# Later slots for three VectorE side operations in a selective-scan kernel

**Profiler page.** The page is one execution under the profiler, slowest core; times in us unless marked ns, Lnnn a source line. Parts: engine busy times, 40 slices in busy tenths (PEclk is TensorE's granted clock), DMA queues, the critical chain, the costliest instruction groups (busy, mean ns, idle before and its releaser), DMA issues.

```text
span 19616.2 us, 195521 instructions
## 1 busy us (share of the span) xinstructions
PE 15286.7 (78%) x32306; PEld 5654.1 (29%) x32306; DVE 17704.0 (90%) x20130; ACT 12301.4 (63%) x16084; POOL 12803.1 (65%) x13777
## 2 busy tenths in 40 slices
PE   2777878787878787878787878787878787878787
PEld 1332222222222222222222222222222222222222
DVE  8888999999999999999999999999999999999998
ACT  0114666666666666666666666666666666666666
POOL 0004777777777777777777777777777777777776
PEclk9988888888888888888888888888888888888888
DMA  4335777777777777777777777777777777777777
GB/s 169 113 113 191 255 258 255 258 255 258 255 258 255 259 254 259 255 259 255 259 255 259 255 258 255 258 256 258 255 258 256 257 256 258 256 258 256 258 255 236
DMA packets 1353745, 4807.92 MB, mean 245 GB/s; under 512 B 157016, under 2 KB 157536, under 8 KB 1337312
## 3 DMA queue, kind: packets, MB, share of 16 engines
q1 hardware_dynamic: 1256416, 4572.24, 69.5%
q10 hardware_dynamic: 79872, 168.09, 2.8%
q0 software_dynamic: 17408, 67.11, 0.9%
HBM read 4571.69 MB, written 167.77 MB: 242 GB/s over the span
## 4 chain that ended last, share of the span: by engine, by line
PE 28%; DVE 26%; ACT 22%; issue 20%; DVEq 1%; ACTq 1%; DMA 0%; SPq 0%; POOL 0%; POOLq 0%
PE PS L820 14%; DVE arena L1090 13%; ACT arena L610 5%; DVE PS L1081 4%; PE PS L817 4%; DVE arena L1013 4%; PE PS L791 3%; PE PS L800 2%; PE PS L808 2%; ACT L580 2%; ACT wlog L550 1%; ACT arena L580 1%; ACT vab L536 1%; ACT vab L541 1%; ACT wlog L546 1%
## 5 line engine op out<-in xcount | busy, mean ns | idle before, releaser
L383 POOL TENSOR_TENSOR arena<-arena 128x512 f32<-128x512 f32 x8192 | 10603.4, 1296 | 2997.2 <-DVE arena L1090 2793.1
L1090 DVE TENSOR_TENSOR_SCAN arena<-arena,init,PS 128x512 f32<-128x512 f32 x8192 | 10410.4, 1271 | 0.0
L820 PE MATMUL PS<-arena,ident 128*128 128x512 f32 x16384 | 8490.5, 652 | 668.6 <-POOL arena L383 651.2
L610 ACT ACTIVATE arena<-dt,aneg 128x512 f32<-128x512 f32 x8192 | 5645.1, 715 | 3156.8 <-DVE arena L1090 3046.4
L1081 DVE TENSOR_TENSOR PS<-arena,PS 128x512 f32<-128x512 f32 x8192 | 5552.7, 678 | 115.8 <-DVE PS L1057 106.8
L820 PEld LDWEIGHTS PS<-arena,ident 128*128 128x128 f32 x16384 | 3246.8, 207 | 5816.5 <-issue 3432.7
L791 PE MATMUL PS<-yn,wfc 64*128 64x512 f32 x2048 | 1494.8, 1116 | 1611.7 <-DVE dt L1051 1301.5
L377 POOL TENSOR_TENSOR init<-arena,keepc 128x2 f32<-128x2 f32 x4096 | 789.2, 193 | 1822.5 <-DVE arena L1090 1821.6
L817 PE MATMUL PS<-xc,dgd 128*128 128x512 f32 x1024 | 941.8, 1018 | 1051.8 <-DVE yz L1098 1051.8
L748 PE MATMUL PS<-xn,wconv 128*128 128x512 f32 x2048 | 994.0, 607 | 276.0 <-ACT vab L520 276.0
L707 PE MATMUL PS<-arena,dgw 128*128 128x512 f32 x2048 | 940.5, 620 | 313.9 <-DVE dgw L999 169.7
(11 more groups left out here) (152 smaller groups left out, 13726.7 us busy)
## 6 DMA issues: line engine op xcount, KB each, us to landing
arena<-bc_scratch SPq DMA_DIRECT2D x8192, 512.0 KB, 4.8
xn<-xn ACTq DMA_DIRECT2D x512, 128.5 KB, 2.4
arena<-in_x SPq DMA_DIRECT2D x64, 1024.0 KB, 4.8
x_scratch<-arena POOLq DMA_DIRECT2D x64, 1024.0 KB, 4.6
xl<-x_scratch ACTq DMA_DIRECT2D x128, 512.0 KB, 6.3
arena<-x_scratch SPq DMA_DIRECT2D x128, 512.0 KB, 5.2
out_y<-fin SPq DMA_DIRECT2D x128, 512.0 KB, 5.6
arena<-in_x SPq DMA_DIRECT2D x48, 1152.0 KB, 5.0
```

Of the source, the lines that this page charges most:

```text
L383: pool.tensor_tensor(prod[:, r, :], hst[:, r, :], crep[:, q % RING, :], ALU.mult).then_inc(q_prod, 1)
L610: act.activation(decay[:, q % DEEP, :], dt[:, j, c * T:(c + 1) * T], ACT.Exp, scale=aneg[:, n:n + 1]).then_inc(q_exp, 1)
L820: pe.matmul(PS[:, Y_BANK, :], ident[:, :], prod[:, q % DEEP, :], start=False, stop=(n == NS - 1), skip_group_check=True).then_inc(q_sum, 1)
L1090: dve.tensor_tensor_scan(hst[:, q % DEEP, :], decay[:, q % DEEP, :], PS[:, drive_bank(q), :], init[:, q:q + 1], ALU.mult, ALU.add).then_in ...
```

**Starting point.**

| what | value |
|---|---|
| time, median of 3 | 19618.22 us (19617.45 to 19618.71) |
| profiled execution: its time, its span | 19617.87 us, 19616.2 us |
| VectorE (DVE) busy | 17704.0 us, 90% |
| TensorE (PE) busy | 15286.7 us, 78% |
| GpSimd (POOL) busy | 12803.1 us, 65% |
| ScalarE (ACT) busy | 12301.4 us, 63% |
| scan L1090, idle time before it | 0.0 us |
| mean granted TensorE clock | 0.858 |
| DMA, from 5000 to 10000 us | 0.77 of the engines, 256 GB/s |

**Task.**

```python
x = x + L0(_gn(x))
x = x + L1(_gn(x))
# L1: x_norm = layernorm over 256 channels, cut into 4 chunks of DM=64
xz = x @ W_in.T; xc, z = xz[..., :DI], xz[..., DI:]          # DI = 128
xc = silu(causal_conv(xc, 4 taps) + b_conv)
dt = softplus(x_dbl[..., :RK] @ W_dt.T + b_dt)               # x_dbl = xc @ W_xproj.T
h  = exp(dt * A) * h + dt * B * xc                           # 16 states, over 16384 tokens
y  = (sum_n h * C + xc * D_par) * silu(z)
ym = y @ W_outp.T
yn = layernorm(ym, g_norm1, b_norm1)                         # "second norm"
yn = gelu(yn @ W_fc1.T + b_fc1) @ W_fc2.T + b_fc2
ym = yn + skip_scale * xs                                    # "mixing sum"
out = silu(batchnorm(ym @ W_out))
```

**Patch.** Fifteen slot constants change and one call moves; no operation is added or taken away. On VectorE the second norm's product goes from slot 15 to 19, the mixing sum from 25 to 28, the group-norm scale from 9 to 12 for the first half and from 26 to 29 for the second. fc1, GELU and fc2 move by one slot; the skip path, w_out and the final SiLU by two or three; the steps that write and shift the normalised input by four. The residual sum moves from slot 31 of the first half to slot 1 of the second.

```diff
-B_YZ, B_OUTP, B_YMC, B_YVAR, B_YRSTD, B_YN = LAG + 1, 9, 10, 11, 13, 15
-B_FC1, B_GELU, B_FC2, B_XI, B_XK = 19, 21, 23, 25, 26
-U_LOADX, U_HAT, U_MEAN, U_CEN, U_SQ, U_VAR, U_RSTD, U_XG, U_XN, U_SHIFT = 0, 3, 4, 5, 6, 7, 8, 9, 10, 11
-U_XG1, U_WOUT, U_FIN, U_RES = 26, 27, 29, 31
+B_YZ, B_OUTP, B_YMC, B_YVAR, B_YRSTD, B_YN = LAG + 1, 9, 10, 11, 13, 19
+B_FC1, B_GELU, B_FC2, B_XI, B_XK = 20, 22, 24, 28, 29
+U_LOADX, U_HAT, U_MEAN, U_CEN, U_SQ, U_VAR, U_RSTD, U_XG, U_XN, U_SHIFT = 0, 3, 4, 5, 6, 7, 8, 12, 14, 15
+U_XG1, U_WOUT, U_FIN, U_RES = 29, 29, 31, 1
...
-                        if j == 0:
-                            if s == U_RES and exists(u - 1):
-                                result(u - 1)
+                        if j == 1 and s == U_RES and exists(u - 1):
+                            result(u - 1)
```

**Outcome.** The edit saved 6.7% of the run time.

The changed kernel takes 18314.03 us (median of 4 runs, 18312.29 to 18315.44) against 19617.83 us before: a ratio of 0.9335, 95% interval 0.9319 to 0.9352. It is 1304 us faster, where the prediction said 1118 us.

A forecast was written before the change was run, and what follows sets the result against it. VectorE was taken to set the scan stage's pace, with only its waits removable: 19618 - 1499 + 290 + 100 = about 18510 us. Forecast 18500 us, range 18300 to 18780.

The forecast's parts named there:

- The main cause: VectorE, 90% busy, sets the scan stage's pace; moving three side operations later removes their waits, 1499 us together.
- 100 us of reserve: Whole kernel: 100 us added for smaller waits, as final SiLU and next z projection come later and TensorE has less slack.
- the step sum's term: VectorE before step sum dt: about 2.3 us wait for GpSimd's L397 in 128 of 256 halves, 290 us returning.
- The mixing sum's wait goes too: VectorE before the mixing sum: the sum comes 5.9 us later, fc1 2.4 us later, so its 633.9 us wait goes.
- The length of that chain: First matmul of fc1 to the end of fc2, ahead of the mixing sum: 14.8 us, read from the old trace.
- the net margin of 3.5 us: Mixing sum's 5.9 us delay against fc1's 2.4 us: net 3.5 us, covering the mean wait of 2.5 us.
- In the neighbouring half the slack holds: Step sum in the other half: the norm wait was only 0.73 us, so no wait returns there.
- The way to the other side: Later w_out and final SiLU delay the next half's step-size chain over 11.7 us a unit: about 19700 us; slower, chance 0.03.

**Why the prediction was right, and where it missed.**

**The main cause held: the change removes VectorE's own waits.** VectorE paces the scans, with no idle time before any scan, so each microsecond it stood before a side operation was a microsecond of the kernel. Its waits before the second norm's product, the mixing sum and the group-norm scale fell from 1499.1 to 98.7 us; with 110.0 us more before the step sum (dt, the last step of the step size) and 14.7 us less work that is -1305.1 us, against a span 1303.9 us shorter. The prediction took 1499 us off and gave 390 us back, 290 us before the step sum and 100 us of reserve. Its sum was 18510 us, its forecast 18500 us, against 18314.03 us measured, which is inside its range of 18300 to 18780 us by only 14 us: the mechanism was right, the room of the range was luck. Of the 196 us between sum and measurement, 180 us are the step sum's term.

**"The mixing sum's wait goes too" held but for 88.3 us, and this move carries the change.** The prediction set a delay of 2.4 us for fc1 (released by the norm's product in the new order) against 5.9 us more for the mixing sum. With the mixing sum and the skip path behind it put back at their old slots, the kernel took 19617.64 us in one run, as before the change: 1407.3 us stood before that sum, though the waits at the norm and the scale stayed away. So the other moves without the consumer at the end of the chain gained nothing: 76.5 us less of waits, 76.5 us more of VectorE's work (its product dt * xc, step size times input, alone took 116.5 us more). With the norm's product alone put back the kernel took 18609.46 us; with the first half's scale and the writing of the normalised input put back, 18423.61 us. The three costs of putting back, 1304, 295 and 110 us, do not add up to the gain: what one move takes away comes back in part at another place as long as the others are not made.

**The length of that chain was a little short.** The prediction carried over 14.8 us from the start of fc1 to the end of fc2, read in a second half (j = 1) of a unit. After the change it is 17.0 us there (9051.53 to 9068.49): ten matmul instructions of totals (L819) stand ahead of fc2, where eight stood before, and they took 6.33 us at a granted clock of 0.70 (9060.30 to 9066.50), where the eight took 4.12 us at 0.87 (9076.60 to 9080.70). So the net margin of 3.5 us was 1.3 us in that half, against a wait of 1.92 us: 0.60 us stayed in the half shown, and 88.3 us in all. With 5.6 and 4.8 us before the scale and the norm's product that is 98.7 us, the size of the prediction's reserve of 100 us by chance: the reserve was meant for the later final SiLU and z projection, behind which VectorE's wait grew from 2.8 to 3.8 us.

**The term that failed: 2.3 us given back before the step sum in the second halves (j = 1) of the units, 290 us.** It assumed that the step-size chain (projection, abs, exp, log, two additions on GpSimd) ends as late after VectorE's gating product (yz, at the start of the half, which also releases TensorE's first total) as before. It ended sooner: the first of its closing additions on GpSimd (L397) ended 25.1 us after that product began in the kernel before (9036.79 to 9061.87), and 23.1 us after it in the kernel after (9022.34 to 9045.42). Before, TensorE was idle for 4.81 us ahead of the first total and then ran at a mean granted clock of 0.63, between the levels of 1.2 and 2.4 GHz: ten matmul instructions in 6.55 us. After, it has no gap there, is granted 1.00, the 2.4 GHz level, and does ten in 4.45 us. The gap is gone because VectorE's gating product, for which TensorE had waited, now ends 20.8 us after the start of fc2 and not 26.1 us after it, while TensorE needs about 21 us for its own work in between; the mixing sum, where VectorE meets fc2, stands three slots nearer to that product. What the gap does was shown on the kernel before: five matmuls in it, whose result nothing reads, made ScalarE's last step ahead of the norm's product end 20.76 us after the gating product and not 23.76 us after it (20.77 us with the full change), took VectorE's wait there from 4.52 to 0.58 us and the kernel from 19617.66 to 19326.88 us. The Trainium skill, on the page "TensorE: Matmul & The Clock Gate", section "Part 1: The HAM clock gate", describes these two levels, an idle one of 1.2 GHz and a busy one of 2.4 GHz; the granted clock here agrees, with 0.50 in the stretch of fc1 before (9067.80 to 9074.80) and 1.00 behind the closed gap.

The shorter chain takes 2.0 us of the 2.3 us away. VectorE itself also came to the step sum 0.9 us later than the prediction had it (23.7 us after the gating product, not 22.8), since the product dt * xc took 1.60 us in this half, where it had taken 0.67 us.

**"In the neighbouring half the slack holds" failed too, in the other direction.** In the first half (j = 0) of the unit shown the step sum now waits 0.85 us; over 128 units that is nearly all of the 110.0 us by which its wait grew, from 26.2 to 136.2 us. Before, VectorE came 28.5 us after the gating product, 2.0 us after GpSimd's L397 had ended. The prediction took only the norm's wait of 0.73 us off its way. Gone as well are the scale's wait of 1.46 us, which stands in the same half, the 0.69 us of the norm's product, which now comes behind the step sum, and 0.91 us of the product dt * xc, which took 1.60 us in that half before and 0.69 us after. VectorE thus comes 3.8 us sooner and the chain ends 1.0 us sooner. So 110.0 us came back where 290 us were forecast: one half gave none and the other more than forecast, and that the two misses offset each other in part was luck.

**The way to the other side did not open.** A later w_out and final SiLU (the prediction had them up to four slots later; they move by two) were feared to hold back the next z projection, and they do: TensorE now waits for the final SiLU ahead of it in 126 of the units, by 52.4 us in all, 0.42 us each. That is too little to reach VectorE, which waits 3.8 us in all before the gating product. With the mixing sum put back the same wait was 3.64 us.

**What to carry to other kernels.**

When one engine paces a pipeline in a fixed order, read its idle time by the instruction behind it, and move each waiting instruction later by more than its wait; then move the consumer at the end of the same chain by more than the chain was delayed, or the wait collects before that consumer: 1407.3 us here, and none of the gain of 1304 us left. When slack is carried over from the old trace to a new order, recompute it with every wait and operation that leaves the way of the pacing engine, and with the other engines' speed after their gaps: an idle gap of 4.81 us on TensorE was followed by matmuls that took 1.5 times as long (6.55 against 4.45 us for ten), on an engine that did not pace the kernel.

**What the runs showed of the hardware.**

Matmuls put into idle gaps of TensorE, which is 78% busy, made the kernel before 1.5% faster (ratio 0.9851), though their result is not used.

The product dt * xc on VectorE took either about 0.68 or about 1.60 us, for the same 128 x 512 float32. It reads both operands from SBUF and writes PSUM. In the kernel after, each of the 129 long ones starts while GpSimd's L389 (the first addition of the step size) is running, and none of the 383 short ones starts while a GpSimd instruction runs. One of each:

```profile
9038.64 1.27 POOL L389 TENSOR_TENSOR rlu<-rlu,vab 128x512 f32<-128x512 f32 x1
...
9038.86 1.60 DVE L1056 TENSOR_TENSOR PS<-dt,xc 128x512 f32<-128x512 f32 x1
...
9039.86 1.73 POOL L383 TENSOR_TENSOR arena<-arena 128x512 f32<-128x512 f32 x1
...
9104.69 0.69 DVE L1056 TENSOR_TENSOR PS<-dt,xc 128x512 f32<-128x512 f32 x1
...
9105.48 1.28 POOL L389 TENSOR_TENSOR rlu<-rlu,vab 128x512 f32<-128x512 f32 x1 [0.97 <-ACT vab L540]
```

The long one ended at 9040.46, 0.55 us after GpSimd's instruction ended at 9039.91, and GpSimd's next instruction was stretched in turn, to 1.73 us. The Trainium skill, page "SBUF — State Buffer", section "SBUF: two separate sides", says that a VectorE operation with two SBUF inputs and a GpSimd operation that reads SBUF take an exclusive lock on a shared port pair, and that the later one waits for the whole instruction; the 1.60 us agree with it. Which of the two comes first depends on the waits upstream. With the gap filled, L389 began sooner in the second half and the product was long in both halves: the group cost 580.8 us there, against 462.5 us before and 466.4 us after the change. That the lock is the cause was read from the timelines and not isolated by a run.
